# Score products on 32 rows of the TensorE array in place of 128, in a fused attention and mixture-of-experts layer

## Chip, cores and metric

One core of one Trainium2 chip runs the kernel. The metric is device time in microseconds from launch to end; lower is better.

## What is computed

The input x is 2048 tokens of 256 numbers. It is normalised per token (`_layernorm`), and the result xn feeds two branches whose outputs are added to x:

```
q = xn @ Wq + bq;  k = xn @ Wk + bk;  v = xn @ Wv + bv     16 query heads, 4 key heads, 16 numbers each
q, k = rotary embedding of q, k
attn = einsum('bikgd,bjkd->bkgij', qg, k) * scale           scale = 16 ** -0.5
p = softmax(where(causal, attn, min))
out = einsum('bkgij,bjkd->bikgd', p, v) @ Wo
ffn = top-2-of-8 experts of 176 units, weighted, + sigmoid(xn @ g) * shared expert of 704 units
```

Four query heads share one key head. Each head's products have a depth of only 16 numbers.

## The kernel before

**Stages.** A prologue (normalisation, projections, rotary embedding, routing, splitting the expert weights into two parts) ends at about 90 us. Then a loop of two turns does the whole attention and the whole expert branch; each turn takes two of the four key heads with the eight query heads that belong to them, and half of the tokens of the experts. An epilogue (output projection, sums, stores) closes the kernel.

**Layout of a key head.** Four query heads stand under one another in `q_st`, each in a strip of 32 partitions (`ROW` = 32): 16 rows of its numbers, two rows that are used below, the rest zero. `k_z` has one copy of the keys for each of the four query heads h; in copy h only the strip of head h holds keys (and ones in the two rows), and the other 96 partitions hold zeros. So a product over all 128 partitions gives the scores of head h alone: the zeros cancel the other heads.

**The two kinds of score product.** A *score* step (line L1119) makes the scores of 128 queries against up to 512 keys in a bank of `ps_m`; for the last key block a second product (L1122, the identity against `mask_m`) adds the causal mask to the same bank. VectorE takes the row maxima from it (`max`, L962). The maxima of a block of 512 queries are turned (*turn_max*, L1132) and joined to the queries as two more rows (`join`, L983), so that the second product already has the maximum subtracted. An *escore* step (L1145) makes the same scores the other way round, 128 keys against up to 512 queries, in a bank of `ps_e`; ScalarE takes the exponential (`exp`, L736). A *values* step (L1162) multiplies the exponentials of the four heads with `v_st`, which has 32 columns, and puts the four results in the four strips of `ps_o`: four products on a quarter of the array's columns each. `turn_out` (L1173) turns the sums back.

**The expert branch** runs in tiles in between: *gate* and *up* (L1192) are four 128x256 products in fp32r each, *down* and *rest* (L1209) three each.

**Buffers.** `ps_m` and `ps_e` have two banks each (`M_BANKS`, `E_BANKS`). A score step waits on `m_free` until VectorE has read the step two before it; an escore step waits on `e_exp` until ScalarE has read the escore two before it.

**Order.** `plan_body` works out once, from its own lengths and waits, one list of steps for all engines; each engine walks through that list and does its own steps in that order. The list is the same in both turns, and the change leaves it as it is. In a turn TensorE has 320 score steps (128 of them with the mask product behind), 320 escore steps, 80 values steps, 136 gate or up steps, 136 down or rest steps, and 8 each of turn_max and turn_out. A piece of the list, TensorE's steps only, with the head in brackets:

```
score[0]+mask, escore[0], gate, score[1]+mask, escore[1], score[2]+mask, escore[2], score[3]+mask, values,
score[0], escore[3], score[1], escore[0], up, score[2], escore[1], escore[2], score[3], values, escore[3]
```

Of the kernel before, what the change touches and what calls it, by code (L numbers as in the profile page):

```python
# [7 lines left out]
P = 128  # L8
# [10 lines left out]
BLK = 512  # L19
# [4 lines left out]
ROW = 32  # L24
# [17 lines left out]
QTE_RING = 4  # L42
# [15 lines left out]
def width(i, kb):  # L58

    return min(BLK, (i + 1) * P - kb * BLK)  # L60


def key_tiles(b):

    return TPB * (BLOCKS[b][1] + 1)


def first_query(b, j):

    return max(0, (j - TPB * BLOCKS[b][1]) * P)  # L70
# [170 lines left out]
def build(nc, a, out):  # L241
# [22 lines left out]
    with ExitStack() as ctx:  # L264
        def sb(name, shape, dt):
            return ctx.enter_context(nc.sbuf_tensor(name, shape, dt))
# [15 lines left out]
        q_st = sb("q_st", [P, HALF, T], BF16)  # L282


        k_z = sb("k_z", [P, HALF, GROUP, T], BF16)
# [4 lines left out]
        qte = sb("qte", [P, QTE_RING, BLK], BF16)  # L290
# [319 lines left out]
        def _(pool):  # L610
# [24 lines left out]
            with pool.Fori(0, TURNS) as turn:  # L635
                n_w = n_l = 0
                for step in steps:
                    if step[0] == "causal":
                        _, b, j = step
                        off = first_query(b, j)  # L640
                        n = sum(key_tiles(m) for m in range(b)) + j

                        pool.wait_ge(e_exp, turn * n_exps + GROUP * (n + 1) + E_BANKS)
                        pool.sem_inc(causal_go, 1)
                        slot = GROUP * n % P_RING
                        square = prob[:, slot:slot + GROUP, off:off + P]

                        nc.gpsimd.affine_select(out=square, in_=square, pattern=[[0, GROUP], [1, P]],  # L648
                                                compare_op=ALU.is_ge, fill=0.0, base=0,
                                                channel_multiplier=-1).then_inc(causal_ok, 1)  # L650
                    if step[0] == "weigh":
                        _, c, t = step
                        if t == 0:

                            pool.wait_ge(st_c[c % 2], turn * (ST_C * CPB // 2) + ST_C * (c // 2 + 1))

                        pool.wait_ge(a_ok, turn * n_tiles + n_w + 1)
                        nc.gpsimd.tensor_tensor(act_c[:, n_w % 2, :], act_g[:, n_w % 2, :],  # L658
                                                c_c[:, c % 2, 0 if t < ET else 1, :], ALU.mult).then_inc(ac_ok, 1)
                        n_w += 1  # L660
# [18 lines left out]
        def _(act):  # L679
# [47 lines left out]
            with act.Fori(0, TURNS) as turn:  # L727
                n_x = n_g = n_h = 0
                for step in steps:
                    if step[0] == "exp":  # L730
                        _, b, j, h = step
                        off = first_query(b, j)

                        act.wait_ge(e_full, turn * n_exps + n_x + 1)
                        act.wait_ge(pv_done, turn * n_values + n_x // GROUP + 1)
                        nc.scalar.activation(prob[:, n_x % P_RING, off:], ps_e[:, n_x % E_BANKS, off:],  # L736
                                             ACT.Exp, scale=SCALE).then_inc(e_exp, 1)
                        n_x += 1
# [301 lines left out]
        def _(pe):  # L1040
# [28 lines left out]
            for b in range(NB):  # L1069
# [11 lines left out]
                for n in range(KINDS):  # L1081
                    for rot in range(2):
# [4 lines left out]
                        for k in range(KT):  # L1087
                            w = wk[:, k, rot, :] if n == 2 else wq[:, k, rot, n, :]
# [17 lines left out]
            with pe.Fori(0, TURNS) as turn:  # L1106
                n_m = n_x = n_v = 0
                for step in steps:
                    if step[0] == "score":
                        _, b, i, kb, h = step  # L1110
                        half, qb = BLOCKS[b]
                        w = width(i, kb)
                        if b % NB == 0 and i % TPB == 0 and kb == 0 and h == 0:

                            pe.wait_ge(st_q[half], turn * ST_Q + ST_Q)
                        bank = ps_m[:, n_m % M_BANKS, 0:w]

                        pe.wait_ge(m_free, turn * m_slots + n_m + 1)
                        mm = pe.matmul(bank, q_st[:, half, i * P:(i + 1) * P],  # L1119
                                       k_z[:, half, h, kb * BLK:kb * BLK + w], start=True, stop=kb < qb)  # L1120
                        if kb == qb:
                            mm = pe.matmul(bank[:, w - P:w], ident[:, :], mask_m[:, :], start=False, stop=True)  # L1122
                        mm.then_inc(m_full, 1)
                        n_m += 1
                    if step[0] == "turn_max":
                        b = step[1]
# [3 lines left out]
                        bank = ps_m[:, n_m % M_BANKS, :].bitcast(BF16)  # L1130
                        for t in range(TPB):
                            mm = pe.transpose(bank[:, t * P:(t + 1) * P], cmat[:, b % QTE_RING, t, :], ident[:, :])  # L1132
                        mm.then_inc(m_full, 1)
                        n_m += 1
                    if step[0] == "escore":
                        _, b, j, h = step
                        half, qb = BLOCKS[b]
                        off = first_query(b, j)
                        if j == 0 and h == 0:

                            pe.wait_ge(qte_ready, turn * n_blocks + b + 1)
                        bank = ps_e[:, n_x % E_BANKS, :]

                        pe.wait_ge(e_exp, turn * n_exps + n_x + 1)
                        mm = pe.matmul(bank[:, off:], k_z[:, half, h, j * P:(j + 1) * P],  # L1145
                                       qte[:, b % QTE_RING, off:], start=True, stop=True)
                        mm.then_inc(e_full, 1)
                        n_x += 1
                    if step[0] == "values":
                        _, b, j = step  # L1150
                        half = BLOCKS[b][0]
                        off = first_query(b, j)
# [8 lines left out]
                        for h in range(GROUP):  # L1161
                            mm = pe.matmul(ps_o[ROW * h:ROW * (h + 1), off:], v_st[:, half, j, :],  # L1162
                                           prob[:, (GROUP * n_v + h) % P_RING, off:],
                                           start=(j == 0), stop=(j == key_tiles(b) - 1), skip_group_check=True)
                        mm.then_inc(pv_done, 1)
                        n_v += 1
                    if step[0] == "turn_out":
                        b = step[1]
# [3 lines left out]
                        for t in range(TPB):  # L1172
                            mm = pe.transpose(ps_m[:, n_m % M_BANKS, t * P:(t + 1) * P], o_sb[:, t * P:(t + 1) * P],  # L1173
                                              ident_f[:, :])
                        mm.then_inc(m_full, 1)
                        n_m += 1
                    if step[0] in ("gate", "up"):
# [12 lines left out]
                        for k in range(KT):  # L1190
                            for half_w in range(2):
                                mm = pe.matmul(ps_gu[:, tile % GU_BANKS, g, :], w_gu[half_w][:, k, g, t, :],  # L1192
                                               x_c[:, c % 2, k, :], start=(k == 0 and half_w == 0),
                                               stop=(k == KT - 1 and half_w == 1))
                        if g == 1:
                            mm.then_inc(gu_full, 1)
                    if step[0] in ("down", "rest"):
# [10 lines left out]
                        for n, (hp, wp) in enumerate(((h_hi, 0), (h_hi, 1), (h_lo, 0))):  # L1208
                            mm = pe.matmul(ps_d[:, m, :], hp[:, tile % F_RING, tokens], w_dn[wp][:, t, :],  # L1209
                                           start=(t == 0 and m == 0 and n == 0), stop=(t == FT - 1 and n == 2),  # L1210
                                           skip_group_check=True)
# [110 lines left out]
```

## Time and profile before

| | us |
|---|---|
| three timed runs, median (lowest to highest) | 691.39 (690.18 to 691.68) |
| the profiled execution: span from first to last instruction | 686.6 |
| median of the timed runs less that span | 4.8 |
| TensorE busy in the span | 610.5 |
| VectorE busy in the span | 556.0 |
| ScalarE busy in the span | 456.1 |

The profile gives the profiled execution by its span alone; its own time is taken as that span and the 4.8 us that the timed runs have around it. Starts of matmuls are recorded; their ends are modelled and reach into the next matmul, so a busy TensorE is not one at its peak. The chain of waits, in order of time, gives each piece only up to the next piece's part, and is therefore the better measure of what a product takes of TensorE's time.

### The profile page before, as it was taken

What the parts mean: (1) busy time and instruction counts of PE and PEld (TensorE: products, weight loads), DVE (VectorE), ACT (ScalarE), POOL (GpSimd) and SP (SyncE); (2) the same over time, 40 slices, a digit from 0 to 9 for tenths busy, and PEclk for the clock granted to TensorE, in tenths of its full rate; (3) what the DMA queues carried; (4) which work ended last, traced back from release to release, by engine and by line L of the source; (5) the groups of instructions that cost most, each with busy time, mean ns of one, the idle gap of its engine ahead of it and who ended that gap; (6) DMA issues with size and microseconds to landing.
All of it is one profiled execution on the core that took longest, in us unless ns stands there. A gap on an engine that the chain in (4) does not pass through costs nothing.

```text
span 686.6 us, 16340 instructions
## 1 busy us (share of the span) xinstructions
PE 610.5 (89%) x4344; PEld 426.0 (62%) x4418; DVE 556.0 (81%) x1231; ACT 456.1 (66%) x1000; POOL 283.2 (41%) x367
## 2 busy tenths in 40 slices
PE   3451699999999999999997999999999999999983
PEld 1221478757755586666775688568555676666772
DVE  6999699989989999898522999999898989896224
ACT  3564153485488848888883543873888668888873
POOL 2586255424513253233362555235223442323562
PEclk9785799999999999999998999999999999999996
DMA  8636510100000000300002001000100001100027
GB/s 256 197 115 207 157 25 1 32 17 1 1 32 2 18 2 1 70 1 18 1 2 83 8 2 33 16 2 1 32 1 17 2 2 45 27 13 5 2 75 249
DMA packets 32944, 30.44 MB, mean 44 GB/s; under 512 B 13488, under 2 KB 26176, under 8 KB 32848
## 3 DMA queue, kind: packets, MB, share of 16 engines
q1 hardware_dynamic: 31712, 24.92, 12.1%
q0 software_dynamic: 1136, 4.39, 2.3%
q8 instruction: 42, 0.69, 0.4%
q14 instruction: 54, 0.44, 0.2%
HBM read 19.99 MB, written 8.66 MB: 42 GB/s over the span
## 4 chain that ended last, share of the span: by engine, by line
PE 75%; DVE 13%; issue 5%; DMA 3%; ACT 1%; SPq 0%; POOL 0%; DVEq 0%; POOLq 0%; ACTq 0%
PE ps_gu L1192 18%; PE ps_e L1145 17%; PE ps_m L1119 17%; PE ps_d L1209 13%; PE ps_o L1162 6%; DVE mx L962 3%; DVE prob L844 3%; PE ps_m L1122 2%; DMA scr_y<-room 1%; DMA scr_g<-c_t 1%; DMA room<-scr_y 1%; DVE stats L806 1%; PE ps_m L1173 1%; PE ps_m L1132 1%; DVE qte L851 1%
## 5 line engine op out<-in xcount | busy, mean ns | idle before, releaser
L962 DVE TENSOR_REDUCE mx<-ps_m 128x1 f32<-128x512 f32 (+3 forms) x640 | 370.1, 606 | 44.9 <-PE ps_m L1122 25.1
L736 ACT ACTIVATE prob<-ps_e 128x512 bf16<-128x512 f32 (+3 forms) x640 | 317.9, 533 | 57.1 <-PE ps_e L1145 46.3
L1119 PE MATMUL ps_m<-k_z,q_st 128*128 128x512 bf16 (+3 forms) x598 | 207.1, 354 | 7.7 <-issue 3.6
L1192 PE MATMUL ps_gu<-x_c,w_gu 128*128 128x256 f32 x1088 | 205.1, 314 | 3.5 <-DVE room L1018 2.5
L1145 PE MATMUL ps_e<-qte,k_z 128*128 128x512 bf16 (+3 forms) x610 | 198.7, 349 | 2.6 <-DVE mx L962 0.6
L658 POOL TENSOR_TENSOR room<-room,c_c 128x256 f32<-128x256 f32 x136 | 99.5, 732 | 245.7 <-DVE room L1010 231.3
L1192 PEld LDWEIGHTS ps_gu<-x_c,w_gu 128*128 128x128 f32 x1088 | 159.5, 193 | 17.9 <-DVE room L1018 3.3
L1209 PE MATMUL ps_d<-w_dn,h_hi 128*128 128x256 f32 x544 | 138.5, 338 | 0.0
L664 POOL TENSOR_TENSOR h_lo<-room,h_hi 128x256 fp32r<-128x256 f32 x136 | 99.3, 731 | 64.2 <-ACT h_hi L758 63.5
L750 ACT ACTIVATE room<-ps_gu 128x256 f32<-128x256 f32 x136 | 52.3, 384 | 71.8 <-PE ps_gu L1192 71.2
L1209 PEld LDWEIGHTS ps_d<-w_dn,h_hi 128*128 128x128 f32 x544 | 93.3, 192 | 9.6 <-issue 0.5
L1119 PEld LDWEIGHTS ps_m<-k_z,q_st 128*128 128x128 bf16 x640 | 61.5, 97 | 60.5 <-DVE mx L962 21.6
L1145 PEld LDWEIGHTS ps_e<-qte,k_z 128*128 128x128 bf16 x640 | 60.5, 97 | 51.1 <-ACT prob L736 26.2
L758 ACT CAST h_hi<-room 128x256 fp32r<-128x256 f32 x136 | 55.2, 406 | 55.1 <-DVE room L1018 28.0
L1018 DVE TENSOR_TENSOR room<-ps_gu,room 128x256 f32<-128x256 f32 x136 | 56.8, 418 | 24.9 <-POOL h_lo L664 17.2
L1209 PE MATMUL ps_d<-w_dn,h_lo 128*128 128x256 f32 x272 | 76.4, 281 | 0.0
L1010 DVE SCALAR_TENSOR_TENSOR room<-room,ps_gu 128x256 f32<-128x256 f32 x136 | 56.4, 415 | 22.0 <-ACT room L750 18.6
L648 POOL TENSOR_SCALAR_AFFINE_SELECT prob<-prob 128x512 bf16<-128x512 bf16 x64 | 40.7, 636 | 51.5 <-ACT prob L736 51.2
L1162 PE MATMUL ps_o<-prob,v_st 128*32 128x512 bf16 (+3 forms) x640 | 58.8, 358 | 1.9 <-issue 0.7
L1122 PE MATMUL ps_m<-mask_m,ident 128*128 128x128 bf16 x256 | 55.4, 224 | 0.4
L1209 PEld LDWEIGHTS ps_d<-w_dn,h_lo 128*128 128x128 f32 x272 | 51.2, 188 | 0.0
L1162 PEld LDWEIGHTS ps_o<-prob,v_st 128*32 128x32 bf16 x640 | 16.4, 93 | 39.5 <-issue 24.9
(119 smaller groups left out, 331.7 us busy)
## 6 DMA issues: line engine op xcount, KB each, us to landing
x_c<-scr_x SPq DMA_DIRECT2D x10, 256.0 KB, 2.7
room<-in_wdn POOLq DMA_DIRECT2D x4, 544.0 KB, 4.8
scr_y<-room SPq DMA_DIRECT2D x8, 256.0 KB, 2.0
room<-in_wgu SPq DMA_DIRECT2D x3, 544.0 KB, 5.9
k_z<-in_wgu SPq DMA_DIRECT2D x3, 544.0 KB, 8.3
q_st<-scr_q SPq DMA_DIRECT2D x20, 64.0 KB, 2.5
k_z<-scr_k SPq DMA_DIRECT2D x20, 64.0 KB, 2.6
c_c<-scr_e SPq DMA_DIRECT2D x10, 128.0 KB, 2.5
```

What stands on the lines that cost most here:

```text
L658: nc.gpsimd.tensor_tensor(act_c[:, n_w % 2, :], act_g[:, n_w % 2, :], c_c[:, c % 2, 0 if t < ET else 1, :], ALU.mult).then_inc(ac_ok, 1)
L664: nc.gpsimd.tensor_tensor(h_lo[:, n_l % F_RING, :], h_sb[:, n_l % 2, :], h_hi[:, n_l % F_RING, :].bitcast(F32), ALU.subtract).then_inc(lo_ ...
L736: nc.scalar.activation(prob[:, n_x % P_RING, off:], ps_e[:, n_x % E_BANKS, off:], ACT.Exp, scale=SCALE).then_inc(e_exp, 1)
L962: nc.vector.tensor_reduce(mx[:, i % TPB, h, kb:kb + 1], ps_m[:, n_m % M_BANKS, 0:width(i, kb)], AX.X, ALU.max).then_inc(m_free, 1)
L1010: nc.vector.scalar_tensor_tensor(out=act_g[:, n_g % 2, :], in0=tanh[:, n_g % 2, :], scalar=1.0, in1=ps_gu[:, n_g % GU_BANKS, 0, :], op0=AL ...
L1018: nc.vector.tensor_tensor(h_sb[:, n_h % 2, :], ps_gu[:, n_h % GU_BANKS, 1, :], act_c[:, n_h % 2, :], ALU.mult).then_inc(h_ok, 1)
L1119: mm = pe.matmul(bank, q_st[:, half, i * P:(i + 1) * P], k_z[:, half, h, kb * BLK:kb * BLK + w], start=True, stop=kb < qb)
L1122: mm = pe.matmul(bank[:, w - P:w], ident[:, :], mask_m[:, :], start=False, stop=True)
L1145: mm = pe.matmul(bank[:, off:], k_z[:, half, h, j * P:(j + 1) * P], qte[:, b % QTE_RING, off:], start=True, stop=True)
L1162: mm = pe.matmul(ps_o[ROW * h:ROW * (h + 1), off:], v_st[:, half, j, :], prob[:, (GROUP * n_v + h) % P_RING, off:], start=(j == 0), stop=( ...
L1192: mm = pe.matmul(ps_gu[:, tile % GU_BANKS, g, :], w_gu[half_w][:, k, g, t, :], x_c[:, c % 2, k, :], start=(k == 0 and half_w == 0), stop=( ...
L1209: mm = pe.matmul(ps_d[:, m, :], hp[:, tile % F_RING, tokens], w_dn[wp][:, t, :], start=(t == 0 and m == 0 and n == 0), stop=(t == FT - 1 a ...
```

## The change

Line L1119 reads the 32 partitions of its head from `q_st` and `k_z`, in place of all 128, and L1145 reads the same 32 of `k_z` and `qte`. Outputs, waits, signals, the order of steps, the buffers, the zeros in `k_z` and the loads stay.

```diff
@@ score
-                        mm = pe.matmul(bank, q_st[:, half, i * P:(i + 1) * P],
-                                       k_z[:, half, h, kb * BLK:kb * BLK + w], start=True, stop=kb < qb)
+                        rows = slice(ROW * h, ROW * (h + 1))
+                        mm = pe.matmul(bank, q_st[rows, half, i * P:(i + 1) * P],
+                                       k_z[rows, half, h, kb * BLK:kb * BLK + w], start=True, stop=kb < qb)
@@ escore
-                        mm = pe.matmul(bank[:, off:], k_z[:, half, h, j * P:(j + 1) * P],
-                                       qte[:, b % QTE_RING, off:], start=True, stop=True)
+                        rows = slice(ROW * h, ROW * (h + 1))
+                        mm = pe.matmul(bank[:, off:], k_z[rows, half, h, j * P:(j + 1) * P],
+                                       qte[rows, b % QTE_RING, off:], start=True, stop=True)
```

## Rows read from the trace of the kernel before

**Rows 1.** The page: span, busy time and share of each engine.

```profile
span 686.6 us, 16340 instructions
PE 610.5 (89%) x4344; PEld 426.0 (62%) x4418; DVE 556.0 (81%) x1231; ACT 456.1 (66%) x1000; POOL 283.2 (41%) x367
```

**Rows 2.** The page: shares of the chain of work that ended last.

```profile
PE 75%; DVE 13%; issue 5%; DMA 3%; ACT 1%; SPq 0%; POOL 0%; DVEq 0%; POOLq 0%; ACTq 0%
```

**Rows 3.** Busy time by stretch, with the granted clock (PEclk) behind the engines.

```profile
core 0: us, PE busy (x) PEld busy (x) DVE busy (x) ACT busy (x) POOL busy (x), PEclk, DMA share, GB/s
0.00:90.00 90.00, 42.00 (x237) 25.71 (x241) 76.46 (x190) 37.40 (x59) 46.29 (x34) 0.77 0.60 182
130.00:340.00 210.00, 206.87 (x1469) 137.13 (x1497) 184.38 (x390) 162.78 (x354) 72.15 (x103) 1.00 0.05 14
340.00:365.00 25.00, 24.78 (x194) 19.64 (x194) 7.05 (x20) 22.07 (x57) 15.86 (x24) 1.00 0.04 7
365.00:400.00 35.00, 28.79 (x208) 21.84 (x210) 23.45 (x59) 13.76 (x37) 13.68 (x21) 0.90 0.16 41
400.00:620.00 220.00, 216.35 (x1538) 148.97 (x1565) 199.68 (x421) 155.97 (x343) 82.95 (x118) 1.00 0.06 15
620.00:660.00 40.00, 39.64 (x308) 29.93 (x312) 17.96 (x50) 34.83 (x80) 18.77 (x28) 1.00 0.01 2
```

**Rows 4.** The chain in order of time, a score-only stretch: start us, us, what.

```profile
199.74 0.22 PE ps_m L1119
199.96 0.22 PE ps_e L1145
200.17 0.33 PE ps_o L1162 x4
200.50 0.32 PE ps_m L1119
200.83 0.22 PE ps_e L1145
```

**Rows 5.** The same view at 340 us, with an expert tile behind values.

```profile
340.15 0.23 PE ps_e L1145
340.38 0.47 PE ps_gu L1192 x4
340.85 0.23 PE ps_e L1145
341.08 0.33 PE ps_o L1162 x4
341.42 0.67 PE ps_gu L1192 x4
```

**Rows 6.** Weight loads by form: busy us, mean ns | idle before, and what ended it.

```profile
L1119 PEld LDWEIGHTS ps_m<-k_z,q_st 128*128 128x128 bf16 x640 | 61.5, 97 | 60.5 <-DVE mx L962 21.6 <-issue 16.7 <-DVEq L987 2.1
L1145 PEld LDWEIGHTS ps_e<-qte,k_z 128*128 128x128 bf16 x640 | 60.5, 97 | 51.1 <-ACT prob L736 26.2 <-issue 4.8
L1162 PEld LDWEIGHTS ps_o<-prob,v_st 128*32 128x32 bf16 x640 | 16.4, 93 | 39.5 <-issue 24.9 <-ACT prob L736 8.1 <-POOL prob L648 2.1
```

**Rows 7.** The values products of 512 columns, by form.

```profile
L1162 PE MATMUL ps_o<-prob,v_st 128*32 128x512 bf16 x448 | 44.7, 390 | 1.6 <-issue 0.7
```

**Rows 8.** Waits for the consumers of the score banks: us in total, times, longest us.

```profile
PEld ps_e L1145 <- ACT prob L736: 26.2, 106, 0.4
DVE mx L962 <- PE ps_m L1122: 25.1, 66, 3.2
PEld ps_m L1119 <- DVE mx L962: 21.6, 79, 0.8
DVE mx L962 <- PE ps_m L1119: 12.6, 52, 0.4
```

**Rows 9.** Timeline of TensorE at 200 us: start us, us, products in order.

```profile
201.46 0.38 PE L1145 MATMUL ps_e<-qte,k_z 128*128 128x512 bf16 x1
201.68 0.38 PE L1119 MATMUL ps_m<-k_z,q_st 128*128 128x512 bf16 x1
201.90 0.22 PE L1122 MATMUL ps_m<-mask_m,ident 128*128 128x128 bf16 x1
201.95 0.38 PE L1145 MATMUL ps_e<-qte,k_z 128*128 128x512 bf16 x1
```

## The prediction

> **What bounds the kernel now.** I read the page first, then busy time by stretch, the chain in order of time, the weight loads and the waits. The page has TensorE busy for 610.5 of 686.6 us and the chain of waits gives it 75% of the span [rows 1, 2]. By stretch it is plainer: in the two dense stretches, 130 to 340 and 400 to 620 us, TensorE is busy 206.9 of 210 and 216.4 of 220 us, and in the ends of the two turns (340 to 365, 620 to 660) 64.4 of 65 us [rows 3]. Since modelled ends flatter that share, I looked at the chain in order of time: a 512-column product takes 0.22 us there whether it is a score or an escore, one follows the other without a pause, and four expert products take 0.47 us [rows 4, 5]. TensorE therefore bounds the loop: what is added to its stream is added to the span, and what is taken off comes off the span until VectorE is full. VectorE is next: 184.4 of 210 and 199.7 of 220 us in the dense stretches [rows 3], so it has 45.9 us left there.
>
> **What the change takes away.** Not work per product. A product still streams the same columns, and the 0.22 us for 512 of them is what the columns cost: the values products use a quarter of the array as well, and each group of four still has 0.33 us [rows 4]. What a quarter can give is company. The four values products of a group run together: 448 of them, 112 groups, are busy for 44.7 us, so 0.40 us from first start to modelled end for four of 390 ns each [rows 7]. Two neighbouring score or escore products of different heads now use different strips of rows, and write to different banks, so they could run together in the same way.
>
> How many neighbours are there? I went through the planner's list. In one turn 278 pairs of score or escore products follow one another with nothing between; 58 of them are of the same head (score[0], escore[0]), and 220 of different heads. Adding up the smaller width of each of the 220 pairs gives 95,360 columns; at 0.216 us for 512 (the 0.22 of the rows, which run 0.43 to 0.44 us for two) that is 40.2 us a turn, **80.4 us** in both, if each pair overlaps fully. That needs the second bank to be free when the first product starts. In the trace, 106 + 79 of the 1280 score weight loads wait for ScalarE or VectorE to free it [rows 8], 14.5%; I take these as pairs lost and keep 85.5%: **-68.7 us**. The bounds are 0 and -80.4.
>
> **What it adds: changes of shape.** In the kernel before only the values products have another array shape (128 rows by 32 columns) than the rest. The rows show what that costs. Where the stream goes from a full product into values, the values piece of the chain has 0.33 us for 512 columns, 0.11 over a score; the score behind it has 0.32, 0.10 over [rows 4]. With an expert tile behind values, the tile has 0.67 in place of 0.47, 0.20 over [rows 5]. The cause can be read too: the values' weight load does not go ahead of the product in front; 24.9 us of idle time before it end with nothing that the trace names [rows 6], where a score's load runs beside the product in front.
>
> After the change there are three shapes: full (mask, turns, experts), strip of rows (scores, escores), strip of columns (values). From the list, in one turn:
>
> - into a strip product from another shape: 80 before; after 294 (full to score or escore) + 67 (values to those) + 61 (those to values) + 19 (full to values) = 441. Further 361 at 0.11 us: 39.7 us.
> - back into a full bf16 product (score, mask or turn): 70 before, 136 after, 128 of them the mask behind its own score. Further 66 at 0.10: 6.6 us.
> - back into an expert tile: 10 before, 178 after. Further 168 at 0.20: 33.6 us.
>
> That is 79.9 us a turn, **+159.8 us** in both. These prices come from strips of columns; for strips of rows the trace of before has no product. I take them whole, since values is the only product on part of the array and its row is the nearest there is. The low bound is 0 (only column strips pay). The high bound adds the 58 pairs of the same head, 116 in all, whose second load may not go ahead either, at 0.10 each: +11.6, so 171.4 us.
>
> Whether the row can be carried over is the open point, and a rule speaks to it, against the change. The Trainium skill, TensorEngine Tiling (Array Packing), Key Properties, says that changing the tiling mode, not just the tile, drains the TensorE, and its list of modes has 32x128 as one of its own. By that rule all 595 further changes a turn pay, as in my sum; by the row taken narrowly, strips of rows pay nothing and the sum is the overlap alone. The trace agrees with the rule for the one strip that it has, values [rows 4, 5].
>
> **Edits at nothing.** Weight loads of 32 rows: still 128 columns; values' loads of 32 columns have 93 ns against 97 [rows 6], so nothing to gain either way, and inside the prices above. Waits, signals, DMAs and the other engines' instructions are untouched; VectorE and ScalarE get their banks later, and their idle time, mostly behind TensorE already [rows 8], grows. Nothing covers added TensorE time in the loop, as the busy shares show.
>
> **Sum.** +159.8 - 68.7 = +91.1 us on the span of 686.6, so 777.7; with the 4.8 us around it, by which the median of 691.39 exceeds the span, **782.5 us**.
>
> **Rivals.**
>
> 1. *Strips of rows change shape for free, and neighbours overlap* (faster). For it: nothing in the trace ties the price to any part strip, and values differ in columns. Against: every change of shape that the trace has is paid for. It decides from the point where the price falls under 68.7/159.8, 43% of mine. The gain is cut by VectorE, which has 45.9 us left in the dense stretches [rows 3] and will not be fed without a gap; I put it at -40, about **651 us**, between 640 and 690. The Trainium skill, TensorE: Matmul & The Clock Gate, section on packing small matmuls, recommends just this slicing and gives 3.07x for four strips of 32 rows at 512 columns; no row here shows that. With two banks of each kind, the company here is mostly two.
> 2. *The price is about half*, as drain without an exposed load: +79.9 - 68.7 = +11, about **703 us**, between 690 and 727. For it: half of what a visit to values costs lies on either side, and one side may be the column strips' own. Against: both sides are shown alike, 0.11 and 0.10 [rows 4].
> 3. *Full price, no overlap*, since each product has a wait of its own in front: +160 to +171, about **851 us**. Against: values' four products start together, but they share one wait; that is why I don't exclude it.
> 4. *The clock falls*: in 0 to 90 us, where TensorE is busy 47% of the time, the granted clock is 0.77, and in 365 to 400 us 0.90 at 82% [rows 3]: means over time at 2.4 and at 1.2 GHz. If the gaps of the drains bring 0.77 in the two dense stretches and ends, their 495 us grow by about 30%: over 900 us. Against: the gaps are 0.1 us each, between busy products.
> 5. *The products are issued as full ones after all*, zeros or not: 691 us, no change.
>
> **Chances.** Forecast 0.60; cheap strips (faster) 0.15; half price 0.12; no overlap 0.07; clock 0.03; no effect 0.03. About 0.2% is what a measurement of this kernel can tell from no change. Half price puts 0.09 on slower, 0.01 on the same, 0.02 on faster. Slower: 0.60 + 0.09 + 0.07 + 0.03 = 0.79; same 0.04; faster 0.17. The range takes in the forecast (from all pairs overlapped with half of the expert price gone, to none overlapped), the half price and the full price without overlap, 690 to 855 us; outside lie cheap strips and the clock, 0.18.
>
> **What would show it.** In the chain of the changed kernel, a score behind a tile at 0.32 or so, a mask product behind its score at 0.15 in place of the 0.05 to the next start [rows 9], a tile behind an escore at 0.67; loads of scores and escores with far more idle time ended by nothing named than 16.7 and 4.8 us [rows 6]; an escore that starts with hardly a gap after a score of another head, where 0.22 us stand now [rows 9]; VectorE waiting more for scores than 25.1 + 12.6 us [rows 8]; the clock at 1.00. Wrong would be: tiles behind escores still at 0.47 (then rival 1), neighbours still 0.22 apart (rival 3), or products still of 128 rows (rival 5).

## The result, and the profile after

The changed kernel takes **1077.78 us** (median of 4 runs, 1058.57 to 1092.6) against 691.15 (690.18 to 691.68) before: ratio 1.543, 95% interval 1.532 to 1.554. The ratio leaves out the two slowest of the four runs, whose granted clock was 0.602 and 0.595 against 0.617 and 0.609. The forecast was 782.5, at most 855. The direction was right, the size far off.

The page of the changed kernel, its first part, the granted clock in 40 slices, and the chain by engine, beside [rows 1, 2]:

```profile
span 1056.8 us, 16414 instructions
PE 990.3 (94%) x4418; PEld 528.3 (50%) x4418; DVE 573.2 (54%) x1231; ACT 478.1 (45%) x1000; POOL 283.7 (27%) x367
...
PEclk8756995575555765555555997556555585555567
...
PE 88%; DVE 6%; issue 2%; DMA 1%; ACT 1%; SPq 0%; POOL 0%; POOLq 0%; DVEq 0%; ACTq 0%
```

VectorE, ScalarE and GpSimd work about as long as before (573.2, 478.1 and 283.7 us against 556.0, 456.1 and 283.2); TensorE is the chain. The line that has no like before is PEclk: most slices of the loop stand at 5, the lower of the clock's two levels, 1.2 GHz in place of 2.4. From the first score to the last values the records of the granted clock have half clock for 758 of 963 us; before, for 12 of 593. In stretches, as in [rows 3], here cut where the clock changes:

```profile
core 0: us, PE busy (x) PEld busy (x) DVE busy (x) ACT busy (x) POOL busy (x), PEclk, DMA share, GB/s
96.00:157.00 61.00, 60.51 (x371) 38.37 (x370) 50.08 (x105) 25.85 (x62) 26.32 (x37) 1.00 0.03 10
158.00:218.00 60.00, 59.74 (x233) 31.67 (x232) 32.64 (x60) 23.75 (x52) 14.11 (x20) 0.50 0.01 5
233.00:355.00 122.00, 120.98 (x483) 55.84 (x483) 64.58 (x122) 55.96 (x116) 22.48 (x32) 0.50 0.02 8
376.00:583.00 207.00, 202.26 (x794) 107.40 (x793) 75.08 (x176) 90.54 (x192) 44.00 (x63) 0.50 0.06 15
584.00:645.00 61.00, 60.51 (x367) 38.26 (x366) 50.08 (x105) 25.69 (x62) 26.31 (x37) 1.00 0.04 10
```

TensorE is busy all the time at either level, with 371 products in 61 us at full clock and 233 in 60 at half. These are other parts of the list, so the counts alone prove little; the chain below shows that the same kinds of product are slower. Where the clock is still full, the chain shows whether the changes of shape cost what the prediction said, beside [rows 4, 5]. First 149 to 151 us (2.4 GHz), then 380 to 383 us (1.2 GHz):

```profile
149.57 0.67 PE ps_gu L1194 x4
150.24 0.32 PE ps_m L1120
150.55 0.21 PE ps_e L1147 x2
150.77 0.33 PE ps_o L1164 x4
151.10 0.32 PE ps_m L1120
```

```profile
380.19 1.15 PE ps_gu L1194 x4
381.34 0.54 PE ps_m L1120
381.88 0.01 PE ps_e L1147
381.88 0.55 PE ps_o L1164 x2
382.43 0.53 PE ps_m L1120
```

At full clock these are the forecast's prices to the hundredth: a tile behind a strip product 0.67 (0.47 in [rows 5] without a change), a score from another shape 0.32 (0.22 in [rows 4]), values 0.33. At half clock the streaming doubles and the change of shape does not: a score has 0.54, that is 0.43 for its columns and 0.11 for the change. The pair is the other thing to see here: an escore behind a score of another head adds 0.01 (381.88 us). The timeline of TensorE at the first of the two places, 149.5 us, has such a pair's starts (us, us, what):

```profile
149.50 0.74 PE L1194 MATMUL ps_gu<-x_c,w_gu 128*128 128x256 f32 x4
150.17 0.39 PE L1120 MATMUL ps_m<-k_z,q_st 32*128 32x512 bf16 x1
150.17 0.60 PE L1147 MATMUL ps_e<-qte,k_z 32*128 32x512 bf16 x2
150.70 0.40 PE L1164 MATMUL ps_o<-prob,v_st 128*32 128x512 bf16 x4
```

Score and first escore start together where 0.22 us lay between them in [rows 9], and the products are of 32 rows, as the change says. Counted over the trace in order of start, 328 score or escore products begin within 20 ns of the one before; the list has 440 neighbours of different heads, so that is 75% by number: 282 for the 341 pairs that run at half clock (83%), but 46 for the 99 at full clock (46%). Not all 328 are neighbours of the list. In 42 places a score and an escore start in the reverse of their order there: where the list has score[2], escore[2], score[3], escore[3], the two scores start together at 166.83 us and the two escores at 167.23, so a product on a free strip went ahead of one that had its own strip to wait for. The weight loads show the changes of shape from the other side (us in total, times, longest us):

```profile
PEld ps_m L1123 <- issue: 68.4, 194, 0.8
PEld ps_gu L1194 <- issue: 64.4, 158, 0.8
PEld ps_d L1211 <- issue: 63.1, 159, 0.8
PEld ps_o L1164 <- issue: 47.9, 115, 0.8
PEld ps_m L1120 <- issue: 43.1, 152, 3.5
```

The idle time that nothing explains, 24.9 us before the values' loads in [rows 6], now stands before each kind of load. Not all of it is the price of a change of shape, as half clock lengthens it too: one stage of p1 below has 79.0 us of it without any change of shape. In e3 below, at full clock for nearly all of its loop, L1123 has 41.3 us and L1194 40.5.

### The profile page after: what moved, and what is told of

It reads as the page before. It is cut to its first block, busy times and chain, and to the rows that moved or that the text cites. A ratio compares the mean times of both kernels' runs of the same rounds, so it can differ in the third digit from the quotient of the medians.

```text
span 1056.8 us, 16414 instructions
## 1 busy us (share of the span) xinstructions
PE 990.3 (94%) x4418; PEld 528.3 (50%) x4418; DVE 573.2 (54%) x1231; ACT 478.1 (45%) x1000; POOL 283.7 (27%) x367
## 4 chain that ended last, share of the span: by engine, by line
PE 88%; DVE 6%; issue 2%; DMA 1%; ACT 1%; SPq 0%; POOL 0%; POOLq 0%; DVEq 0%; ACTq 0%
PE ps_gu L1194 23%; PE ps_d L1211 18%; PE ps_e L1147 17%; PE ps_m L1120 17%; PE ps_o L1164 6%; PE ps_m L1123 5%; DVE prob L844 2%; PE ps_m L1175 1%; DVE mx L962 1%; PE ps_m L1133 1%; DMA scr_y<-room 1%; DMA room<-scr_y 1%; ACT prob L736 1%; DVE stats L806 1%; DVE qte L851 0%
## 5 line engine op out<-in xcount | busy, mean ns | idle before, releaser
L1120 PE MATMUL ps_m<-k_z,q_st 32*128 32x512 bf16 (+3 forms) x640 | 270.3, 485 | 6.5 <-issue 3.2
L1194 PE MATMUL ps_gu<-x_c,w_gu 128*128 128x256 f32 x1088 | 273.7, 392 | 0.5 <-DVE w_dn L945 0.5
L1147 PE MATMUL ps_e<-qte,k_z 32*128 32x512 bf16 (+3 forms) x640 | 270.3, 502 | 2.8 <-ACT prob L736 2.8
L1194 PEld LDWEIGHTS ps_gu<-x_c,w_gu 128*128 128x128 f32 x1088 | 212.1, 270 | 68.4 <-issue 64.4
L1211 PE MATMUL ps_d<-w_dn,h_hi 128*128 128x256 f32 x544 | 180.0, 426 | 0.0
L1211 PEld LDWEIGHTS ps_d<-w_dn,h_hi 128*128 128x128 f32 x544 | 119.6, 272 | 65.7 <-issue 63.1
L1120 PEld LDWEIGHTS ps_m<-k_z,q_st 32*128 32x128 bf16 x640 | 56.3, 97 | 104.8 <-issue 43.1
L1147 PEld LDWEIGHTS ps_e<-qte,k_z 32*128 32x128 bf16 x640 | 51.4, 98 | 77.4 <-ACT prob L736 30.6
L1211 PEld LDWEIGHTS ps_d<-w_dn,h_lo 128*128 128x128 f32 x272 | 76.5, 281 | 0.0
L1123 PE MATMUL ps_m<-mask_m,ident 128*128 128x128 bf16 x256 | 69.4, 271 | 0.0
L1123 PEld LDWEIGHTS ps_m<-mask_m,ident 128*128 128x128 bf16 x256 | 25.7, 100 | 74.7 <-issue 68.4
```

Source lines behind the costliest of these rows:

```text
L1120: mm = pe.matmul(bank, q_st[rows, half, i * P:(i + 1) * P], k_z[rows, half, h, kb * BLK:kb * BLK + w], start=True, stop=kb < qb)
L1147: mm = pe.matmul(bank[:, off:], k_z[rows, half, h, j * P:(j + 1) * P], qte[rows, b % QTE_RING, off:], start=True, stop=True)
```

## The experiments

**Theories.** *Rows*: the clock falls because products on 32 rows keep too little of the array at work. *Gaps*: it falls because each change of shape empties the array; this is the prediction's fourth rival. *Overlap*: it falls because products run side by side. Each run below has one time and one profile unless more are given; the kernel before took 689.06 on the chip of the first four.

**One kind alone.** Scores on 32 rows, escores as before (e1), and the reverse (e2). Each is one half of the diff.

> Scores on 32 rows, escores on 128 as before. From the list of steps: 740 changes of shape a turn (755 with both kinds, 160 before), at the prices of the prediction +134 us, and hardly a pair left that can overlap (3 a turn), -1 us: 824 us if the granted clock stayed where it was (0.957). Theory rows (the clock falls because products on 32 rows keep too little of the array at work): half of the score products are full again, so a mean clock well above the 0.617 of the changed kernel, 0.75 to 0.9, and 850 to 950 us. Theory gaps (the clock falls because each change of shape empties the array): nearly as many changes as with both kinds, so a clock near 0.62 and over 1000 us.

> Escores on 32 rows, scores on 128. 627 changes of shape a turn: +120 us by the prices, 49 pairs a turn can overlap, -14 us: 797 us at the clock of before. Theory rows: clock 0.75 to 0.9, 830 to 930 us, and alike to the run with scores alone. Theory gaps: clock a little above that of the changed kernel, 0.65 to 0.7, 950 to 1030 us.

Measured: e1 811.62 us, clock 0.942; e2 781.75 us, clock 0.952 (the kernel before: 0.953). Gaps falls in e1: nearly all the changes of shape, hardly a loss of clock. Rows had the direction, but expected more loss: half of the score and escore products on 32 rows cost almost no clock.

**64 rows in place of 32 (e3).**

```diff
-                        rows = slice(ROW * h, ROW * (h + 1))
+                        rows = slice(2 * ROW * (h // 2), 2 * ROW * (h // 2 + 1))
```

in both places.

> Both kinds on the 64 rows of two heads, in place of 32: the same 755 changes of shape a turn, twice the rows at work, 127 pairs a turn in different halves, -39 us: 812 us at the clock of before. Theory rows: a clock clearly above 0.617, 0.75 or more, and 850 to 950 us. Theory gaps: the clock stays at about 0.62, and the time is that of the changed kernel or a little longer, 1060 to 1120 us.

Measured: 811.85 us. The span and granted clock of its core:

```profile
core 0: 810.0 us, clock 0.938
```

The same list with the same 755 changes of shape all but keeps the clock when a product has 64 rows. This is the run that separates rows from gaps. That it lands on the expected 812 is partly chance: 137 products start within 20 ns of the one before, where 85.5% of 254 pairs were counted on; 48 us of its loop stand at half clock, against 12 in the kernel before; and the prices come out about a tenth too high in e1, e2 and e4.

**Full rows, with changes of shape (e4).** Ahead of each score of the kernel before:

```diff
+                        pe.matmul(bank[0:ROW, 0:16], v_st[:, half, 0, :], q_st[:, half, 0:16], start=True, stop=True)
```

> The kernel before, all score products on 128 rows, with one more product ahead of each score: 16 columns in the shape of the values products (128 rows by 32 columns) into the bank that the score then overwrites. 717 changes of shape a turn, at the prices +117 us, and the 640 small products some 0.03 us each, +19: 827 us at full clock. Theory rows: the clock stays at 0.93 or more, 790 to 850 us. Theory gaps: it falls as in the changed kernel, 0.6 to 0.7, over 1000 us.

Measured: 795.38 us, clock 0.950. The 557 changes of shape a turn over the 160 of the kernel before cost 106 us, 0.095 us each, and no clock to speak of (0.950 against 0.953). So the small products cost next to nothing beside their changes of shape, which I had not expected; a stage of p1 below says the same.

**All heads on one strip (e5).** `rows = slice(0, ROW)` and copy 0 of `k_z` in both products of the changed kernel; the heads 1 to 3 of each group get the scores of head 0.

> The changed kernel with every head on the strip and the keys of head 0 (all four heads then have the scores of head 0): the same 755 changes of shape and the same 32 rows a product, but no two products on different strips, so nothing overlaps. At the clock of before 691 + 160 + 12 at most = 851 to 863 us. Theory rows: the clock falls as in the changed kernel, 0.55 to 0.65, over 1050 us. Theory overlap: it stays at 0.93 or more, 840 to 870 us.

Measured: 1209.25 us, clock 0.581. Without any overlap the clock falls further, half clock for 957 of 1114 us of the loop. The theory of overlap is out; products side by side do not take the clock but help to keep it, as p1 below shows by itself.

**Products alone (p1).** A kernel with nothing but 128x512 bf16 products on TensorE, in stages; one stage line, the first strip's:

```
for i in range(300):
    pe.matmul(banks[0][:, :], flat[0:ROW, 0:P], flat[0:ROW, 512:1024], start=True, stop=True)
```

> Products alone, none of the kernel's work (the output is zeros): stages of 128x512 bf16 products, each stage behind 150 full ones. By the rows of the kernel before, full products stand 0.216 us apart at the granted clock 1.0. Theory rows: 300 products on one strip of 32 rows, one after another without a change of shape, lose the clock within the stage (0.43 us apart then); on two strips in turn they run in pairs, 0.11 us a product at full clock; on four strips 0.054 us and the clock stays; 300 on 64 rows keep it or lose it later; full and strip in turn, 0.64 us a pair by the prices, keep more of it than the strips alone. Theory overlap (the clock falls because products run side by side): one strip keeps 1.0, two and four strips lose it. Theory chance: no stage loses it.

The stages in windows (TensorE's products, its weight loads, GpSimd, then the clock): full; the change to one strip; one strip; two strips; four strips; 64 rows; full and strip in turn; one strip of 32 columns.

```profile
60.00:94.00 34.00, 33.84 (x156) 15.40 (x158) 0.00 (x0) 1.00 0.00 0
94.00:99.00 5.00, 4.85 (x21) 1.93 (x21) 0.00 (x0) 0.93 0.00 0
99.00:219.00 120.00, 120.00 (x282) 41.16 (x280) 0.00 (x0) 0.50 0.00 0
...
255.00:297.00 42.00, 42.00 (x392) 18.52 (x390) 0.00 (x0) 1.00 0.00 1
331.00:373.00 42.00, 42.00 (x788) 20.15 (x778) 0.00 (x0) 1.00 0.01 2
406.00:470.00 64.00, 64.00 (x298) 27.92 (x297) 0.00 (x0) 1.00 0.00 1
504.00:631.00 127.00, 125.22 (x391) 37.09 (x397) 0.00 (x0) 1.00 0.00 0
...
783.00:826.00 43.00, 43.00 (x200) 19.21 (x198) 0.00 (x0) 1.00 0.00 1
```

And the groups of its products by line (strip alone, 64 rows, four strips, strip of columns, two strips):

```profile
L46 PE MATMUL bank<-xs 32*128 32x512 bf16 x300 | 124.6, 614 | 0.1
...
L60 PE MATMUL bank<-xs 64*128 64x512 bf16 x300 | 64.9, 376 | 0.0
L56 PE MATMUL bank<-xs 32*128 32x512 bf16 x800 | 43.3, 374 | 0.0
L74 PE MATMUL bank<-xs 128*32 128x512 bf16 x200 | 43.3, 379 | 0.0
L51 PE MATMUL bank<-xs 32*128 32x512 bf16 x400 | 43.3, 374 | 0.0
```

One strip, product behind product, no change of shape and no idle time: the clock drops to 1.2 GHz 3.7 us after the stage begins and stays there: 0.216 us a product until then, as long as a full one, 0.427 after it, 0.415 over the whole stage (124.6 / 300). The same number on 64 rows stays at 2.4 GHz, 0.216 us. Two strips in turn run at 0.108 us a product, four at 0.054, all at 2.4 GHz: two and four times the rate of full products. Full and strip in turn kept the clock, 0.64 us a pair (127.9 us from the first start of the stage to the next stage's, for 200 pairs), that is 0.43 for two products and 0.21 for two changes of shape. So the prices of the prediction hold for strips of rows in a measurement by themselves. Two more stages, which the expectation does not name, bear on the argument. Products on one strip of 32 columns, with all 128 rows, one after another, use the same quarter of the array; they keep 2.4 GHz for their whole 43 us, at 0.216 us each (L74). So it is the rows that count and not the share of the array, and the theory of rows has to be read that way. A full product and a 16-column one as in e4, in turn, take 0.435 us together: 0.22 over the full one, which the two changes of shape account for. p1 also leaves a question: the kernel has full products in between as well, and lost the clock.

**The mix (p2).** One full product, then n on the same strip, over and over; last, one full and four strips side by side.

> Products alone again (the output is zeros): one full product and then 2, 3, 4 or 8 products on one strip of 32 rows, over and over; last, one full product and one on each of the four strips. Each stage stands behind 150 full products. Theory rows, with p1 (full and strip in turn kept 2.4 GHz, strips alone lost it): the clock is kept with 2 or lost from 3 or 4 strips to a full product on, and lost with 8; lost stages have 0.41 to 0.43 us a strip product in place of 0.216. With four strips side by side it is kept, 0.64 us for a group of five. Rival (in the kernel, something else than the strips takes the clock): kept in all of them.

Windows of the stages with 2, 3, 4 and 8 strip products to a full one, a stage of full ones between the first two, and the last stage:

```profile
82.00:219.00 137.00, 137.00 (x275) 20.78 (x275) 0.00 (x0) 0.50 0.00 0
225.00:254.00 29.00, 29.00 (x136) 13.16 (x135) 0.00 (x0) 1.00 0.00 1
259.00:404.00 145.00, 145.00 (x302) 28.10 (x302) 0.00 (x0) 0.50 0.00 0
...
443.00:577.00 134.00, 134.00 (x286) 29.59 (x285) 0.00 (x0) 0.50 0.00 0
...
617.00:770.00 153.00, 153.00 (x340) 41.67 (x340) 0.00 (x0) 0.50 0.00 0
...
805.00:882.00 77.00, 77.00 (x596) 23.32 (x594) 0.00 (x0) 1.00 0.00 1
```

Two strip products to a full one already lose the clock, where the expectation still had it kept; one does not (p1); four that run together keep it. The full products in the losing stages are slow too, and a stage of full ones gets 2.4 GHz back. That the kernel is such a mix is not shown. In its stretches at full clock above, 25% of TensorE's products are strips, at half clock 29 to 37%, part of them in company; fewer than the half in p1's stage of full and strip in turn, which kept the clock. Its products differ in width, and their order changes from step to step. That 32 rows are needed for the loss is shown by e3, which has the same list; whether the changes of shape help the strips to take the clock, as they do not by themselves (e4), is open.

**Masked scores back on 128 rows (e6).**

```diff
-                        rows = slice(ROW * h, ROW * (h + 1))
+                        rows = slice(ROW * h, ROW * (h + 1)) if kb < qb else slice(0, P)
```

in the score product alone.

> The changed kernel with the 128 masked scores of a turn back on 128 rows; 512 of 640 products of a turn stay on 32. 593 changes of shape a turn, +126 us by the prices of the prediction, 191 pairs a turn, -54 us with the 75% of pairs that ran together in the changed kernel: 763 us at the clock of before. Theory rows: more rows at work than in the changed kernel, fewer than with one kind alone (320 of 640), so a clock between 0.617 and 0.94 and 800 to 1000 us.

Measured: 856.42 us, clock 0.814: between the changed kernel and the halves, as rows says.

**Strips only where they have company (h2, h1).** A function over the list marks the runs of score and escore products with at least two (h2) or one (h1) neighbouring pairs of different heads:

```diff
+    strips = in_company(2)
...
-                        rows = slice(ROW * h, ROW * (h + 1))
+                        rows = slice(ROW * h, ROW * (h + 1)) if step in strips else slice(0, P)
```

> Strips of 32 rows only in runs of score and escore products with at least two neighbours of different heads: 193 of the 640 products of a turn; the rest on 128 rows. 232 changes of shape a turn, +21 us by the prices; 132 pairs, -44 us: 668 us, faster than before by 3%, if the clock stays. Theory rows: with under a third of the products on few rows the clock stays at 0.94 or more. Theory gaps: stays as well. VectorE, 92% busy in places, may take part of the gain: 668 to 690.

> Strips of 32 rows in all runs with at least one pair of different heads: 404 of 640 products of a turn, 361 changes of shape, +56 us by the prices, 220 pairs, -69 us: 678 us if the clock stays, 665 to 700. Theory rows: 63% of the products on few rows, twice what the runs with one kind had beside overlap, so the clock may fall here (under 0.85, over 750 us). Theory gaps: the clock stays.

Measured, against 690.75 for the kernel before: h2 695.56 us, ratio 1.008, interval 1.0055 to 1.0105; h1 between 705.72 and 742.51 in six runs, by and large the slower the lower the granted clock (0.940 to 0.877), with no interval. Neither beats the kernel before, so the expected 3% of h2 did not come. Fewer of its pairs run together than expected: for 264 pairs of different heads, 89 products start within 20 ns of the one before. The loads of scores and escores still wait for VectorE and ScalarE about as long as in [rows 8], so a lack of free banks is the likely reason:

```profile
PEld ps_m L1138 <- DVE mx L980: 24.6, 82, 0.8
PEld ps_e L1165 <- ACT prob L754: 24.4, 93, 0.7
```

A third of the pairs is worth a third of the 51.6 us of full overlap, 17, less than the 21 of its changes of shape, and 12 us more of the loop stand at half clock (24 against 12). That accounts for the sign of the result, not for its size to the microsecond. In the changed kernel far more ran together at half clock (83%) than at full (46%); that a late TensorE finds its banks free fits this, but is not shown: its loads still wait 40.2 and 30.6 us for VectorE and ScalarE.

## Why the prediction was wrong

**The bound** was right: TensorE bounds the loop, and what the change adds there came out in the time. The direction was no luck: with the clock nearly kept, e1 and e2 are slower than the kernel before by 123 and 93 us.

**The price of a change of shape** was right in size, and carrying it from strips of columns to strips of rows was right: 0.32, 0.67 and 0.33 us in the chain at full clock, 0.21 for two changes in p1. The Trainium skill, TensorEngine Tiling (Array Packing), Key Properties, names such a change a drain; p1 agrees, and shows 0.104 us a change. In sum it was about a tenth too large: e1, e2 and e4 were expected at 133, 106 and 136 us over the kernel before, 19 of the 136 for e4's small products, and came at 123, 93 and 106. The largest class, into a strip, stood at 0.11 where p1 has 0.104 on average, which is about half of that; the rest is open.

**The overlap** was right in kind and too large in size. The 75% of the whole trace comes mostly from half clock. At full clock it is 46 for 99 pairs, 137 for 254 in e3 and 89 for 264 in h2, a third to a half, not 85.5%. At the clock that the sum assumed, half of the 80.4 us would be 40, in place of 68.7 (an estimate from these counts).

**The step that failed is the clock.** The sum took every duration from rows at 2.4 GHz and held the clock there; its loss was a rival with a chance of 0.03, argued away because "the gaps are 0.1 us each, between busy products". The argument about gaps was sound, and e3 and e4 bear it out: with products on 64 or 128 rows, gaps take hardly any clock (0.938 and 0.950). But the rival had the wrong mechanism. The clock falls with products on 32 rows that run one at a time, without any gap (p1) or with gaps (p2, e5). What the prediction had read, busy share against clock in [rows 3], has only products on all rows in it and could not show this. The size: in the loop 758 us stand at half clock. A tile with its change has 0.67 us at full clock and 1.15 at half, a score 0.32 and 0.54; by these rows the 758 us would be some 59% of it, about 447, at full clock, so the clock costs about **310 us**, and the changed kernel without that loss would have a span of about 750 us (an estimate from those rows, with as many pairs together as at half clock; with the 46% of full clock it is some 20 us more), against the 777.7 of the sum.

The Trainium skill, TensorE: Matmul & The Clock Gate, Part 1, ties the clock to how busy the engine has been. In the one-strip stage of p1 TensorE is busy 120.00 of 120 us at 0.50, so a busy engine alone does not hold it; the measurement decides. The Trainium skill, TensorE: Matmul & The Clock Gate, section on packing small matmuls, has 3.07x for four strips. p1 shows four times the rate of full products, 0.054 us against 0.216, in a stream where nothing waits for a bank; here too the measurement decides.

What stays open: which mix of strip and full products the clock still bears in the kernel, where widths and company change from step to step, and whether changes of shape lower that limit. e1 and e2 with half of the score and escore products on strips hold it, e6 with 512 of 640 holds it in part.

## What to carry to other kernels

A product on a quarter of the array's rows takes as long as a full one (0.216 us for 512 columns at 2.4 GHz in p1), pays about 0.1 us for each change of shape (0.2 into an fp32r tile), and gains only if another strip runs beside it, which needs neighbours of the same shape and free banks. Alone it can also take the clock of the whole engine, full products included, so here zeros in the unused rows are cheaper than leaving the rows out. Before costing an edit of TensorE's shapes from rows at full clock, ask what keeps the clock there, and look at the granted clock of the first run.

## What the hardware showed that I had not expected

A stream of 32-row products without a gap lost the full clock within 3.7 us, while the same stream on 64 rows, on two strips in turn, or on a strip of 32 columns with all rows, kept it. One strip product to one full product kept it, two to one did not. And a change of shape costs the same 0.1 us at either clock (0.54 against 0.43 for a score at 1.2 GHz, 0.32 against 0.22 at 2.4). A product on a free strip can start ahead of one that stands before it in the program and waits for its own strip: 42 times in the changed kernel, 26 in e3, never in e1 or e5.
